# A four-sample kernel on eight cores: one Silu quarter ahead, three residual buffers, and half of a depth-wise convolution on VectorE

## The chip, the cores and the metric

The program runs on all 8 cores of one Trainium2 chip. The batch of 32 samples is split into 4 samples a core, and the cores do not talk to each other. The metric is the device time of the slowest core in microseconds (us).

## What is computed

Each sample is a 96x32x32 block `x`. Four residual layers follow each other, each behind a group norm over groups of three channels:

```
x = x + L0(gn(x))   # attention, 6 heads of 16; q: depth-wise 3x3 convolution, batch norm, 1x1 convolution; k and v: the same with stride 2
x = x + L1(gn(x))   # attention over channels (96x96), softmax, 1x1 convolution
x = x + L2(gn(x))   # state-space layer: xz = W_in x; u = silu(conv3(xin) + b); (dt, B, C) = W_x u; dt = softplus(W_dt dt + b)
                    #   h[t] = exp(dt A) h[t-1] + dt u B;  y = h C + u D;  out = W_out (y * silu(z)),  16 states, 192 channels, 1024 steps
x = x + L3(gn(x))   # pooled centres, similarity of tokens and centres, arg max, aggregation, 1x1 convolution
```

## The kernel before

A channel or a token is a partition, the 1024 positions lie along the free axis, and most tiles are 512 of them wide (a half). All is float32 but for the three-part bf16 splits of Q, K and B.

The work of one sample is written as six lanes, which are Python generators that issue one or a few instructions for each letter of a table: **F** (`first_*`: norm g0, the q convolution as nine accumulating matmuls for each half, L528, the k and v taps on GpSimd, L749 and L764), **A** (`second_*`: 24 score maxima, the exponentials P, L657, the row sums and the projection, whose residual is L729), **V** (`late_*` once, then `mid_*`: layer 1, residual `res1` in L1132, norm g2, the eight projections u0_0 to z1_1 into `kept`, Silu, `ranks`, step sizes dt with `abs_relu`, `exp_square`, `logs`, `log1p` L1169), **C** (`scan_*`: 48 tiles a sample; PE spreads B into `bb`, L1563; ScalarE makes the decay `dA`, L1575; VectorE multiplies, L1586, and scans, L1594; GpSimd multiplies by C, L1612), **Y** (`sum_*`: PE sums the tiles in `yb`, L1657, VectorE gates, L1667) and **B** (`back_*`: layer 3). The string `ORDER` holds, for each engine, the letters in the order in which its queue is written. K is a warm matmul on zeros (L1643), whose result is not used. So each queue's order is fixed, and an instruction waits behind the one ahead of it.

In sample 0 `kept` applies Silu to each of the eight projections as it leaves PSUM, and the exponentials P of sample 1's attention stand between them in ScalarE's queue. Silu and Exp are in different tables. Later samples keep all eight parts plain and run one block of Silu over them behind one table load.

There are two buffers `xres` for the input of layer 3, and one buffer `xc` for its output, which the next sample may write only when the store has landed (`dve.wait_ge(stored, s * 16)`). The term u D is added by GpSimd to the last product of each of the four tile groups (L1619), ahead of the last sum of that group.

## Time and profile before

| what | us |
|---|---|
| median of 3 runs | 884.39 (883.62 to 885.76) |
| the profiled execution, its own time | 885.25 |
| span of its slowest core (core 7) | 883.5 |
| busy in it: PE, VectorE (DVE), ScalarE (ACT), GpSimd (POOL) | 754.5, 621.7, 472.1, 388.6 |

The span is the time from the first to the last instruction of a core. PE's busy time holds the warm matmuls. PEclk is the granted TensorE clock as a share of full speed, and a releaser is what an engine's idle time ended with.

### The profile page before, as it was taken

Reading aid. Unit: us, or ns where it says so; the run is one execution under the profiler, and the core shown is the slowest. Engines: PE = TensorE matmul, PEld = TensorE weight load, DVE = VectorE, ACT = ScalarE, POOL = GpSimd, SP = SyncE. Lnnn points to the kernel's source line nnn. Section 1 sums busy time; section 2 is a strip of 40 time slices with the busy share of each in tenths; the row PEclk is TensorE's granted clock in tenths of the full one; section 3 lists DMA queues with packets and bytes.
Section 4 is the critical chain, followed back from the end, with each engine's and each line's share of the span. In section 5 each row is a group of like instructions: output and inputs, shape, how many; then the busy total and the mean of one; then the engine's idle time right before and its main releaser. Section 6 shows DMA issues by size and latency. Waiting matters only on the chain.

```text
span 883.5 us, 8572 instructions; the slowest of 8 cores (868.2 to 883.5 us)
## 1 busy us (share of the span) xinstructions
PE 754.5 (85%) x2712; PEld 325.8 (37%) x2712; DVE 621.7 (70%) x993; ACT 472.1 (53%) x754; POOL 388.6 (44%) x353
## 2 busy tenths in 40 slices
PE   6988888978898798897997998989969977969797
PEld 2443233322343243233543543324424423424344
DVE  3145065015869799998678898997995799899543
ACT  2013713899533279866544597683547844443141
POOL 3450010004693335855745338563543585557102
PEclk9999988989999799998899998997979999989999
DMA  6041500121236625242127151432312433333000
GB/s 155 9 94 35 65 4 19 23 72 37 70 80 130 139 74 132 46 153 82 60 75 153 32 116 35 153 107 81 92 66 67 97 101 118 107 100 96 19 1 18
DMA packets 36645, 68.73 MB, mean 78 GB/s; under 512 B 3088, under 2 KB 5776, under 8 KB 36472
## 3 DMA queue, kind: packets, MB, share of 16 engines
q1 hardware_dynamic: 36600, 68.19, 30.0%
q8 instruction: 21, 0.34, 0.2%
q14 instruction: 24, 0.20, 0.1%
HBM read 60.43 MB, written 7.60 MB: 77 GB/s over the span
## 4 chain that ended last, share of the span: by engine, by line
PE 34%; DVE 29%; ACT 17%; issue 8%; DMA 5%; POOL 4%; SPq 1%; DVEq 0%; POOLq 0%; ACTq 0%
DVE h L1594 13%; DVE bb L1586 7%; PE yb L1657 6%; PE w L528 5%; PE yb L1643 4%; PE v L884 3%; ACT P L657 3%; DMA Q<-q_parts 2%; PE w L585 2%; PE bb L1563 2%; DVE P L709 2%; POOL hc L1612 2%; PE w L591 1%; PE bb L528 1%; ACT dA L1575 1%
## 5 line engine op out<-in xcount | busy, mean ns | idle before, releaser
L1612 POOL TENSOR_TENSOR hc<-h,cx 128x512 f32<-128x512 f32 x192 | 239.3, 1251 | 242.7 <-DVE h L1594 134.6
L1657 PE MATMUL yb<-hc,w_early 128*128 128x512 f32 x384 | 209.6, 650 | 21.9 <-POOL hc L1612 15.1
L1575 ACT ACTIVATE dA<-dt_first,neg_a 128x512 f32<-128x512 f32 x128 | 91.3, 720 | 99.7 <-DVE h L1594 99.3
L1594 DVE TENSOR_TENSOR_SCAN h<-dA,h,bb 128x512 f32<-128x512 f32 x96 | 122.3, 1274 | 14.1 <-POOL hc L1612 6.7
L1594 DVE TENSOR_TENSOR_SCAN h<-dA,bb 128x512 f32<-128x512 f32 x96 | 116.7, 1216 | 17.1 <-ACT dA L1575 9.1
L1643 PE MATMUL yb<-zero 128*128 128x512 bf16 x405 | 105.7, 403 | 6.7 <-POOL cubic_bias L1831 6.7
L1657 PEld LDWEIGHTS yb<-hc,w_early 128*128 128x128 f32 x384 | 70.7, 202 | 91.0 <-POOL hc L1612 39.2
L1563 PE MATMUL bb<-bcs,sel 128*128 128x512 bf16 x192 | 76.6, 405 | 28.8 <-DVE h L1594 27.8
L1586 DVE TENSOR_TENSOR bb<-bb,dtu_first 128x512 f32<-128x512 f32 x128 | 87.2, 681 | 16.5 <-PE bb L1563 16.5
L1575 ACT ACTIVATE dA<-dt,neg_a 128x512 f32<-128x512 f32 x64 | 45.6, 719 | 39.2 <-DVE h L1594 38.7
L709 DVE TENSOR_REDUCE P<-w 128x2 f32<-128x512 f32 x84 | 53.9, 679 | 16.4 <-PE w L557 15.8
L1643 PEld LDWEIGHTS yb<-zero 128*128 128x128 bf16 x405 | 41.0, 104 | 60.6 <-issue 19.1
L657 ACT ACTIVATE P<-w 128x512 f32<-128x512 f32 x80 | 47.7, 597 | 23.5 <-PE w L591 23.0
L1563 PEld LDWEIGHTS bb<-bcs,sel 128*128 128x128 bf16 x192 | 19.9, 104 | 91.9 <-DVE h L1594 65.4
L528 PE MATMUL w<-xpad,taps_q 96*96 96x512 f32 x108 | 50.7, 611 | 0.8 <-ACT xpad L482 0.8
L591 PE MATMUL w<-Q,K 99*128 99x512 bf16 x80 | 31.8, 398 | 18.0 <-ACT P L657 14.8
L884 PE MATMUL v<-g,win_taps 96*128 96x512 f32 x90 | 45.6, 633 | 0.0
L1586 DVE TENSOR_TENSOR bb<-bb,dtu 128x512 f32<-128x512 f32 x64 | 43.5, 680 | 0.8 <-PE bb L1563 0.6
L557 PE MATMUL w<-K,Q 96*128 96x256 bf16 x168 | 30.1, 292 | 9.7 <-DMA Q<-q_parts 5.9
L749 POOL TENSOR_TENSOR kv_work<-xpad,taps_kv 96x256 f32<-96x256 f32 x36 | 22.2, 620 | 35.9 <-ACT xpad L482 34.1
L772 POOL TENSOR_TENSOR o<-o,P 128x512 f32<-128x512 f32 x12 | 14.9, 1265 | 52.4 <-ACT P L673 52.4
L729 DVE SCALAR_TENSOR_TENSOR xin<-w,w_early,xin 96x1024 f32<-96x1024 f32 x4 | 5.1, 1280 | 41.2 <-PE w L616 41.2
(414 smaller groups left out, 1183.3 us busy)
## 6 DMA issues: line engine op xcount, KB each, us to landing
cx<-c_rows SPq DMA_DIRECT2D x192, 256.0 KB
...
```

What stands on the lines that cost most here:

```text
L528: i = nc.tensor.matmul(q[0:C, half * HT:(half + 1) * HT], taps[:, tap, :], xp3[:, a:a + 16, b:b + W], start=(tap == 0), stop=(tap == 8))
L591: nc.tensor.matmul(banks[n % len(banks)], K[:, hd, kt * 128:(kt + 1) * 128], Q[:, hd, half * HT:(half + 1) * HT], start=True, stop=True).t ...
L657: nc.scalar.activation(P[n % PBUF], banks[n % len(banks)], ACT.Exp).then_inc(at.act.done(f"P{n}"), 1)
L709: nc.vector.tensor_reduce(neg[:, 2 * j:2 * j + 2], MAX_BANKS[s][j % len(MAX_BANKS[s])].rearrange("q (n k) -> q n k", n=2), axis=X, op=ALU. ...
L884: i = nc.tensor.matmul(MID_PLACE[s][part], win[:, tap, i2 * 128:(i2 + 1) * 128], g2[:, tap + c.start:tap + c.stop], start=(tap == 0), stop ...
L1563: nc.tensor.matmul(bb[:, columns(n % 2)], rows, bcs[p][:, columns(half)], start=True, stop=True).then_inc(sc.pe.done(f"b{n}"), 1)
L1575: nc.scalar.activation(dA[n % DBUF][:, :], dt[p][i2][:, columns(half)], ACT.Exp, scale=neg_a[:, k:k + 1]).then_inc(sc.act.done(f"decay{n}" ...
L1586: nc.vector.tensor_tensor(product, product, dtu[p][i2][:, columns(half)], ALU.mult).then_inc(sc.dve.done(f"in{n}"), 1)
L1594: nc.vector.tensor_tensor_scan(state_window(n), dA[n % DBUF][:, :], product, carried(n) if half else 0.0, op0=ALU.mult, op1=ALU.add).then_ ...
L1612: nc.gpsimd.tensor_tensor(hc[n % HCBUF][:, :], state_window(n), cx[n % CBUF][:, :], ALU.mult).then_inc(sc.pool.done(f"hc{n}"), 1)
L1643: nc.tensor.matmul(yb[:, :], zero[:, 0:1].broadcast_to([128, 128]), zero[:, 0:1].broadcast_to([128, HT]), start=not sums["open"], stop=not ...
L1657: nc.tensor.matmul(yb[:, :], ident, hc[n % HCBUF][:, :], start=n in GROUP_START, stop=n in GROUP_END).then_inc(ys.pe.done(f"sum{n}"), 1)
```

## The change

Four things are changed, and the whole table `ORDER` is written anew for them; it has 443 warm matmuls where it had 405.

1. In sample 0 only u0_0 and u1_0 (the first half of u) go through Silu at once, between one load of Silu's table and one of the Ln and Exp table. The other six parts are kept plain, `ranks(0)`, dt0 and its logarithm come ahead of the z parts, and a new `silu` block handles the rest, before `ranks(1)`.
2. `xres` has three buffers, layer 3 writes its result in place, and `xc` is gone. The pooling of layer 3 (`cols`, `rows`) now reads the residual ahead of the norm's last steps, and `pooled` applies the norm to the 64 means.
3. u D is added to the product three tiles ahead of each group's end (`SKIP_AT`).
4. For samples 0 and 1 VectorE makes the nine depth-wise taps of the second half of q into one 96x512 tile (lines 705 and 708 of the changed file), and PE applies the 1x1 convolution with one matmul (its line 533) in place of nine. Sample 0's input is loaded ahead of the weights.

```diff
+SKIP_AT = tuple(n - 3 for n in GROUP_END)
...
-        "FFFVFFFFFFFFFFFAFAFAAAAAAAAAAAAAAAAAAAAAAAAAAAAAVVVVVVVVVVVAAVVAAAAVVVAAVVVAVAVAVVAAVAVAVVVVAVVAVAVAVVAAVAAVVVVAVVAVVCAV"
+        "FFFVFFFFFFFFFFFAFAFAAAAAAAAAAAAAAAAAAAAAAAAAAAAAVVVVVVVVVVAAVVVAAAAVVVAAVVAAAVAAVVVAVVAVVAVVAAVAVVACCCVCVAVAAVCAVCCVVAVV"
...
+        depth = [hc[s][0:C, :] for s in range(FIRST_IN_SCAN + 1)]
+        q_point = hc[FIRST_IN_SCAN + 1][0:C, 0:C]
...
-        xc = sb("xc", [C, T])
...
+                if half and apart:
+                    yield from keys_values()
+                    pe.wait_ge(depth_dve.sem, depth_dve.number(s, "tap8"))
+                    i = nc.tensor.matmul(q[0:C, HT:T], q_point, depth[s], start=True, stop=True)
+                    break
...
-                    if half and tap == KV_TAP and apart:
-                        yield from keys_values()
...
+            if s <= FIRST_IN_SCAN:
+                dve.wait_ge(pr.act.sem, pr.act.number(s, "g0out"))
+                dve.wait_ge(made_dve, MADE_TAPS)
+                for tap in range(9):
+                    window = xp3[:, 16 + tap // 3:32 + tap // 3, tap % 3:tap % 3 + W]
+                    into = depth[s].rearrange("c (h w) -> c h w", w=W)
+                    if tap == 0:
+                        i = nc.vector.tensor_scalar(into, window, wt["qdw"][:, 0:1], None, ALU.mult)
+                    else:
+                        dve.wait_ge(depth_dve.sem, depth_dve.number(s, f"tap{tap - 1}"))
+                        i = nc.vector.scalar_tensor_tensor(into, window, wt["qdw"][:, tap:tap + 1], into, op0=ALU.mult, op1=ALU.add)
+                    i.then_inc(depth_dve.done(f"tap{tap}"), 1)
+                    yield
...
-                pe.wait_ge(in_act.sem, in_act.number(s, "u1_1"))
-                yield from ranks(1)
-                yield from steps_of_time(0, in_act, "u0_1")
-                yield from project("z0_0")
-                yield from project("z1_0", (dbc_act, "dbc1"))
+                yield from steps_of_time(0, dbc_act, "dbc0")
+                yield from project("z0_0", (in_act, "u0_1"))
+                yield from project("z1_0", (in_act, "u1_1"))
...
-                yield from steps_of_time(1, cubic_dve, "cubic0")
-                yield from steps_of_time(2, in_act, "z0_1")
-                yield from steps_of_time(3, cubic_dve, "cubic1")
+                pe.wait_ge(in_act.sem, in_act.number(s, "z0_1"))
+                pe.wait_ge(silu_act.sem, silu_act.number(s, "u1"))
+                yield from ranks(1)
+                yield from steps_of_time(1, in_act, "z1_1")
+                yield from steps_of_time(2, cubic_dve, "cubic0")
+                yield from steps_of_time(3, dbc_act, "dbc1")
...
+                pe.wait_ge(silu_act.sem, silu_act.number(s, "u1"))
...
-                function = ACT.Silu if is_first(s) else ACT.Identity if part[0] == "u" else ACT.Copy
...
+            def silu(c):
+                nc.scalar.preload_act_table_set(SILU)
+                act.wait_ge(in_act.sem, in_act.number(s, IN_PARTS[-1]))
+                for n, tile, c in (("u0", u[0], c), ("u1", u[1], c), ("z0", sz[p][0], slice(0, T)), ("z1", sz[p][1], slice(0, T))):
+                    nc.scalar.activation(tile[:, c], tile[:, c], ACT.Silu).then_inc(silu_act.done(n), 1)
+                nc.scalar.preload_act_table_set(LN_EXP)
+                yield
...
+                act.wait_ge(in_pe.sem, in_pe.number(s, "u1_0"))
...
-                yield from kept("u0_0")
-                yield from kept("u1_0")
+                for i2, part in enumerate(("u0_0", "u1_0")):
+                    nc.scalar.activation(u[i2][:, columns(0)], MID_PLACE[s][part], ACT.Silu,
+                                         bias=wt["convb"][:, i2:i2 + 1]).then_inc(in_act.done(part), 1)
+                nc.scalar.preload_act_table_set(LN_EXP)
+                yield
...
-                yield from ranks(1)
...
-                for part in IN_PARTS[4:]:
-                    yield from kept(part)
-                nc.scalar.preload_act_table_set(LN_EXP)
...
+                for part in IN_PARTS[4:]:
+                    yield from kept(part)
+                yield from silu(columns(1))
+                yield from ranks(1)
...
-                nc.scalar.preload_act_table_set(SILU)
-                act.wait_ge(in_act.sem, in_act.number(s, IN_PARTS[-1]))
-                for n, tile in (("u0", u[0]), ("u1", u[1]), ("z0", sz[p][0]), ("z1", sz[p][1])):
-                    nc.scalar.activation(tile[:, :], tile[:, :], ACT.Silu).then_inc(silu_act.done(n), 1)
-                nc.scalar.preload_act_table_set(LN_EXP)
-                yield
+                yield from silu(slice(0, T))
...
-            if s >= 2:
-                dve.wait_ge(ba.dve.sem, ba.dve.number(s - 2, "res21"))
...
+            if s >= 3:
+                dve.wait_ge(stored, (s - 2) * 16)
...
-            if not is_first(s):
-                dve.wait_ge(stored, s * 16)
+            xc = xres[s % 3]
...
-                nc.vector.tensor_tensor(xc[:, c], ps[half][0:C, :], xres[p][:, c], ALU.add).then_inc(ba.dve.done(f"res2{half}"), 1)
+                nc.vector.tensor_tensor(xc[:, c], ps[half][0:C, :], xres[s % 3][:, c], ALU.add).then_inc(ba.dve.done(f"res2{half}"), 1)
...
+            nc.vector.tensor_reduce(cols, xc[:, :].rearrange("c (n j) -> c n j", j=4), axis=X, op=ALU.add).then_inc(ba.dve.done("cols"), 1)
+            yield
+            dve.wait_ge(ba.dve.sem, ba.dve.number(s, "cols"))
+            for a in range(2):
+                for b in range(2):
+                    i = nc.vector.tensor_reduce(rows[:, (2 * a + b) * 16:(2 * a + b + 1) * 16].rearrange("c (m q) -> c m q", q=4),
+                                                cols.rearrange("c (a m i b q) -> c a b m q i", a=2, m=4, i=4, b=2)[:, a, b],
+                                                axis=X, op=ALU.add)
+                i.then_inc(ba.dve.done(f"rows{a}"), 1)
+            yield
+            dve.wait_ge(ba.dve.sem, ba.dve.number(s, "rows1"))
+            nc.vector.tensor_scalar(rows[:, :], rows[:, :], 1.0 / 16.0, None, ALU.mult).then_inc(ba.dve.done("mean"), 1)
+            yield
...
-            dve.wait_ge(ba.act.sem, ba.act.number(s, "g3out"))
-            nc.vector.tensor_reduce(cols, g3[0:C, :].rearrange("c (n j) -> c n j", j=4), axis=X, op=ALU.add).then_inc(ba.dve.done("cols"), 1)
-            yield
-            dve.wait_ge(ba.dve.sem, ba.dve.number(s, "cols"))
-            nc.vector.tensor_reduce(rows[:, :], cols.rearrange("c (a i b) -> c a b i", i=4, b=4), axis=X, op=ALU.add).then_inc(ba.dve.done("rows"), 1)
-            yield
-            dve.wait_ge(ba.dve.sem, ba.dve.number(s, "rows"))
-            nc.vector.tensor_scalar(xp[0:C, :], rows[:, :], 1.0 / 16.0, None, ALU.mult).then_inc(ba.dve.done("pooled"), 1)
+            dve.wait_ge(ba.dve.sem, ba.dve.number(s, "g3shift"))
+            nc.vector.tensor_scalar(xp[0:C, :], rows[:, :], gnb[:, 24:25], gnb[:, 19:20], ALU.mult, ALU.add).then_inc(ba.dve.done("pooled"), 1)
...
-                if n in GROUP_END:
+                if n in SKIP_AT:
...
+            nc.vector.tensor_scalar(q_point, wt["qpw"], bn["q"][:, 4:5], None, ALU.mult)
...
+            sp.dma_start(xin[0][:, :], xd[0]).then_inc(x_loaded[0], 16)
...
-            sp.dma_start(xin[0][:, :], xd[0]).then_inc(x_loaded[0], 16)
...
```

ScalarE, from the norm g2 of sample 0. Before (P are the exponentials of sample 1's attention, u the projections, `low` and `bcs` the ranks):

```order
L1050 ACT_TABLE_LOAD
L994 ACTIVATE u<-v,w_late 128x512
L657 ACT_TABLE_LOAD
L657 ACTIVATE P<-w 128x512
L994 ACT_TABLE_LOAD
L994 ACTIVATE u<-v,w_late 128x512
L657 ACT_TABLE_LOAD
L657 ACTIVATE P<-w 128x512
L994 ACT_TABLE_LOAD
L994 ACTIVATE u<-bk,w_late 128x512
L657 ACT_TABLE_LOAD
L657 ACTIVATE P<-w 128x512
```

Now:

```order
L1081 ACT_TABLE_LOAD
L1083 ACTIVATE u<-v,w_late 128x512 x2
L1085 ACT_TABLE_LOAD
L664 ACTIVATE P<-w 128x512
L669 ACTIVATE o<-w 128x512
L1015 ACTIVATE u<-bk,w_late 128x512
L1034 ACTIVATE low<-v 128x512
L1037 ACTIVATE bcs<-low 128x512
L664 ACTIVATE P<-w 128x512
L1015 ACTIVATE u<-v,w_late 128x512
L1052 ACTIVATE sz<-v,w_late 128x512
L664 ACTIVATE P<-w 128x512
```

The loads between the exponentials are gone: four stand ahead of the first decay `dA` where there were 17, and ten ahead of the end of sample 1's row sums where there were 21. The projection u0_1 is now a plain copy behind the second load.

PE, the end of sample 0's convolution. Before:

```order
L528 MATMUL w<-xpad,taps_q 96x512 x3
L1700 MATMUL v<-w_early,cos 128x96
L528 MATMUL w<-xpad,taps_q 96x512 x8
L512 MATMUL bk<-dkv,w_early 96x256
L514 MATMUL bk<-w_early,dkv 128x96 x2
L528 MATMUL w<-xpad,taps_q 96x512 x3
L1643 MATMUL yb<-zero 128x512 x28
L430 MATMUL bk<-gna,w_early 96x1
L431 MATMUL bk<-gna,w_early 96x1
```

Now (`hc` holds the nine taps and the 1x1 weights):

```order
L537 MATMUL w<-xpad,taps_q 96x512 x4
L1678 MATMUL yb<-zero 128x512 x8
L1735 MATMUL v<-w_early,cos 128x96
L1678 MATMUL yb<-zero 128x512 x29
L516 MATMUL bk<-dkv,w_early 96x256
L518 MATMUL bk<-w_early,dkv 128x96 x2
L533 MATMUL w<-hc 96x512
L1678 MATMUL yb<-zero 128x512 x27
L434 MATMUL bk<-gna,w_early 96x1
```

Nine matmuls of the second half are one, which stands behind k and v, and 37 warm matmuls stand between the first half and k and v.

VectorE in sample 1, behind the norm g0 and around the first maxima (L730 is the maxima). These rows are new but for the reductions, ahead of which nothing stood between the norm and them:

```order
L705 TENSOR_SCALAR hc<-xpad,w_early 96x512
L708 SCALAR_TENSOR_TENSOR hc<-xpad,w_early,hc 96x512 x5
L730 TENSOR_REDUCE P<-w 128x2 x2
L730 TENSOR_REDUCE P<-v 128x2 x2
```

Six of the nine taps stand ahead of the 24 maxima, and three behind them.

## Rows read from the trace of the kernel before

**Rows 1.** The cores: span and mean granted clock.
```profile
core 1: 868.2 us, clock 0.951
...
core 7: 883.5 us, clock 0.935
```
**Rows 2.** ScalarE's table loads, 154 to 223 us: busy us, mean ns, idle before.
```profile
L657 ACT ACT_TABLE_LOAD x7 | 9.0, 1283 | 0.1
L994 ACT ACT_TABLE_LOAD x3 | 3.8, 1283 | 0.1
L996 ACT ACT_TABLE_LOAD x3 | 3.8, 1283 | 0.1
```
**Rows 3.** Timeline of ScalarE: start us, us, what.
```profile
157.85 1.28 ACT L657 ACT_TABLE_LOAD   x1
159.15 0.60 ACT L657 ACTIVATE P<-w 128x512 f32<-128x512 f32 x1
```
**Rows 4.** Timeline of the opening, engines PE, ACT, POOL and PE.
```profile
6.73 9.16 PE L1643 MATMUL yb<-zero 128*128 128x512 bf16 x32 [6.73 <-POOL cubic_bias L1831]
...
18.96 1.25 ACT L482 ACTIVATE xpad<-xin,gna 96x1024 f32<-96x1024 f32 x1 [1.01 <-DVE gna L474]
...
31.09 1.58 POOL L764 TENSOR_TENSOR dkv<-kv_work,dkv 96x256 f32<-96x256 f32 x2
...
38.82 2.74 PE L528 MATMUL w<-xpad,taps_q 96*96 96x512 f32 x6
41.40 6.29 PE L1643 MATMUL yb<-zero 128*128 128x512 bf16 x28
```
**Rows 5.** Timeline of the maxima and of PE behind them.
```profile
59.45 1.29 DVE L709 TENSOR_REDUCE P<-w 128x2 f32<-128x512 f32 x2 [8.55 <-PE w L557]
...
77.14 1.04 PE L569 MATMUL w<-w_early,P 128*18 128x128 f32 x8
```
**Rows 6.** Line 1169 on VectorE: min, median and max ns, first and last start.
```profile
L1169 DVE SCALAR_TENSOR_TENSOR dtu<-dtu,y x8: 976/1584/1766, 213.5 to 705.1; 128x512 f32<-128x512 f32 x8
L1169 DVE SCALAR_TENSOR_TENSOR sz<-sz,y x2: 676/684/691, 196.1 to 212.9; 128x512 f32<-128x512 f32 x2
```
**Rows 7.** Timeline of VectorE: first scan, sample 1's residual, end of sample 0's scan.
```profile
204.84 1.22 DVE L1594 TENSOR_TENSOR_SCAN h<-dA,bb 128x512 f32<-128x512 f32 x1 [2.10 <-ACT dA L1575]
...
229.49 1.28 DVE L729 SCALAR_TENSOR_TENSOR xin<-w,w_early,xin 96x1024 f32<-96x1024 f32 x1 [0.17 <-PE w L616]
...
364.72 1.28 DVE L1594 TENSOR_TENSOR_SCAN h<-dA,h,bb 128x512 f32<-128x512 f32 x1
366.73 1.22 DVE L1594 TENSOR_TENSOR_SCAN h<-dA,bb 128x512 f32<-128x512 f32 x1
```
**Rows 8.** Groups of ScalarE: Silu over a whole tile.
```profile
L1075 ACT ACTIVATE u<-u 128x1024 f32<-128x1024 f32 x6 | 6.0, 1049 | 0.0
```
**Rows 9.** Stretches: length, busy PE, PEld, DVE, ACT, POOL, PEclk, DMA share, GB/s.
```profile
154.00:205.00 51.00, 42.58 (x131) 13.55 (x131) 6.38 (x9) 47.77 (x63) 3.03 (x2) 0.93 0.20 41
205.00:224.00 19.00, 15.60 (x60) 5.58 (x56) 10.45 (x12) 18.91 (x27) 11.91 (x10) 1.00 0.14 43
224.00:367.00 143.00, 123.76 (x391) 50.38 (x390) 125.36 (x183) 80.85 (x132) 80.25 (x75) 0.95 0.41 100
367.00:547.00 180.00, 158.78 (x559) 72.83 (x559) 150.67 (x233) 111.91 (x182) 98.05 (x86) 0.91 0.35 87
547.00:707.00 160.00, 141.85 (x487) 62.68 (x486) 134.59 (x203) 103.04 (x166) 82.91 (x65) 0.93 0.32 95
707.00:819.00 112.00, 89.21 (x281) 37.79 (x280) 106.31 (x141) 48.97 (x77) 72.44 (x57) 0.92 0.33 102
```
**Rows 10.** Line 1619 on POOL: min, median and max ns.
```profile
L1619 POOL TENSOR_TENSOR hc<-hc,y x16: 1259/1267/1276, 261.5 to 820.8; 128x512 f32<-128x512 f32 x16
```
**Rows 11.** Timeline of VectorE in the tail.
```profile
829.67 1.28 DVE L1425 TENSOR_TENSOR xc<-v,xres 96x512 f32<-96x512 f32 x2 [4.66 <-DMA out<-xc]
...
837.13 1.22 DVE L1436 TENSOR_REDUCE sim<-g 96x256 f32<-96x1024 f32 x1 [1.58 <-ACT g L482]
```

112 lines of the change are left out of this document (57 added, 55 removed).

## Prediction

> **What bounds the kernel now.** I read the cores first. They run the same program and finish between 868.2 us at a granted TensorE clock of 0.951 and 883.5 us at 0.935 [rows 1]: the reader is to see that the time follows the clock, 15.3 us for 0.016. Then the table of stretches, cut at the events of sample 0 [rows 9]. From 154 to 205 us, between the norm g2 of sample 0 and its first scan, ScalarE is busy 47.8 of 51.0 us and VectorE 6.4: one engine holds everything. From 205 to 224 us ScalarE is still busy 18.9 of 19.0. From 224 us on VectorE is the fullest engine (125.4 of 143, 150.7 of 180, 134.6 of 160 and 106.3 of 112 us), with PE close to it or above it, warm matmuls included (123.8, 158.8, 141.9, 89.2). So there are three regimes: a chain of small steps ahead of 154 us, ScalarE alone to 224 us, and VectorE with PE after it. Third, ScalarE's groups of the second regime: 13 table loads stand before the exponentials P (7) and the projections (3 and 3) [rows 2]. Each takes 1.28 us, and the next function starts 1.30 us after the load began [rows 3]. Last, VectorE's timeline: the first scan starts at 204.84, sample 1's attention ends with its residual at 229.49, and sample 0's last scan tile starts at 364.72 [rows 7], six tiles having run before 229.49.
>
> **The change part by part, opening.** The input xpad of the convolution begins at 18.96 us, and 32 warm matmuls stand ahead of the norm's first matmul, 9.16 us [rows 4]. The new queue has 12 there, so 20 x 0.286 = 5.7 us can go, but the weights are loaded second and the taps' weights stand between the norm's steps on VectorE. Bounds -5.7 and 0; I take the middle, -2.9. The convolution then ends at 38.82 + 2.74 = 41.56, which is 22.6 us behind the start of xpad [rows 4]. Of these, 1.3 us pass until xpad is written and 18 taps at 2.74 / 3 = 0.91 us make 16.4, which leaves 4.9 us for k and v, the set-up matmuls and stretches at a lower clock. In the new queue stand nine taps (8.2), 37 warm matmuls at 6.29 / 28 = 0.225 us (8.3) and one q matmul (0.9), besides the same 1.3 and at most the same 4.9: 23.6 us, or 22.3 where no stretch is slow. So the move of nine taps to VectorE buys nothing to speak of here (bounds -0.3 and +1.0, I take 0), not the 8 x 0.91 = 7.3 us of the matmuls removed: the floor is PE's own queue.
>
> GpSimd's k and v taps run beside it; they end at 31.09 + 1.58 = 32.67, 12.5 us behind the end of xpad [rows 4]. VectorE's eight chained taps with a tensor input of their own are 96x512. The nearest row is line 1169: 0.68 us alone, but 1.58 (0.98 to 1.77) where GpSimd works beside it [rows 6]. Nine taps are so 6.2 to 14.2 us, with 5.5 us of set-up work between them, and each may hold GpSimd for its own 0.5 to 0.7 us: GpSimd's chain then ends 12.5 + 9 x 0.55 = 17.5 us behind xpad, inside the 19 to 20 us at which PE comes to k and v. Both are covered by the 37 warm matmuls; at the worst VectorE's end (14.2 + 5.5 = 19.7) just fits or costs 1. The rule of the Trainium skill, GPSIMD Engine Reference, Specifications, says the same against this change: GpSimd shares its SBUF interfaces with VectorE and contends with instructions that have two SBUF inputs. By that rule, the trace agrees (1.58 against 0.68 us), all taps run at the long duration.
>
> In sample 1 VectorE had 8.55 us idle ahead of the maxima [rows 5], and six taps go there (4.1 to 9.5 us), three behind the maxima (2 to 4.7 us, the three-part split of the maxima between them). PE's transposes at 77.14 waited for the last q taps [rows 5], which are now one matmul. The two cancel within 0.5 us. The attention of sample 0 is thus 2.9 us earlier, call it 3 (bounds -6 and +1).
>
> **The Silu quarter.** Of the 17 loads between g2 and the first `dA` four stay: 13 x 1.28 = 16.7 us go. The copies and Silus of the z parts and of u1_1's partner, with some of the P between them, move behind the first scan too: of 47.8 us busy, 16.7 go as loads, and some 6 to 10 us as ten to sixteen functions of 0.6 us each [rows 3] (five of the P, the second ranks, two z parts, and what dt1 to dt3 had done by then). Against that stand waits of about 1 us more for PE, whose projections now alternate with scores. -22 us from g2 to the first scan, with the bounds -16.7 (the loads alone) and -27 (all that moves). First scan: 204.8 - 3 - 22 = 180 us.
>
> **From there to sample 1's residual.** ScalarE loads ten tables where it loaded 21: -11 x 1.28 = -14.1. It gets a second pass for the six parts: two halves of u at 0.6 and two whole z at 1.05 [rows 8], +3.3. Ten more decays come ahead of the row sums, +10 x 0.6 = +6.0. Sum -4.8, with the opening -7.8, of which I take -7: the residual at 222. But by then 17 scan tiles are done and not six. A tile costs VectorE 2.0 us (364.72 to 366.73) [rows 7].
>
> **To the end of sample 0's scan.** The residual comes 7 us earlier, and of VectorE's 125 us of work behind it some 11 x 2.0 = 22 go. If VectorE alone set the pace the next sample's scan would begin 29 us earlier; if layer 1 and 2 of sample 1, which start from that residual, set it, 7 us. VectorE is 88% busy there [rows 9], and nearly all other lanes stand at the same letters at tile 48 in both tables, so that this one time carries to the end. I take -20.
>
> **The rest.** From tile 48 to the last scan the new table has the same work: 0, with +-8 for another order. The tail: res2 no longer waits 4.66 us for the store [rows 11]; its matmuls end near 828.7, so -1.3 is left. u D leaves the last product's path, -1.27 [rows 10]. The pooling (1.22 us for the first step [rows 11], with four small reductions about 2.3) now stands ahead of the norm's last steps, where only 1.1 us were idle: +1.3, and -0.6 for the centres that no longer wait for it. -1.9, I take -2.
>
> **Sum.** -20 - 2 = -22 against the profiled execution's 885.25: 863.3. The median of the runs is 0.9 lower, so 862.4; I say 862.
>
> **Rivals.**
> - *Sample 1's layers set the pace.* Its norm g1 to step sizes is a chain through all engines; for it stands that PE is 87% busy from 224 to 367 us [rows 9], against it that this share holds the B products and the sums of the eleven tiles that now come earlier. The gain is then the residual's 7 us and the tail's 2: 876.
> - *Table loads cost more than their row.* The Trainium skill, ScalarE: Activation LUTs, What ACT_TABLE_LOAD costs, adds a drain of about 1.38 us to each switch, which would add 11 x 1.38 = 15 us of gain, 847. Against it: the next function starts 1.30 us after the load [rows 3]. As a mechanism of this kernel (a flush hidden in the functions around a load) the time would be 885.25 - 22 - 15 = 848.
> - *The clock takes it back, slower.* The stretches behind 224 us run at 0.91 to 0.95 where the engine is full, against 1.00 from 205 to 224 [rows 9]. The new table packs the same PE work, and 38 more warm matmuls, into less time. The cores price the clock at 15.3 / 0.016 = 0.96 us for each 0.001 [rows 1]. The gain of 22 us is gone at a clock of 0.935 - 0.023 = 0.912; at 0.90 the kernel takes 863 + 33 = 896. For it: the second stretch already has 0.91. Against it: 14 us of PE's taps are gone.
> - *The edit does little.* If P's loads came back in another place nothing would be gained; the new queue shows four and ten loads, so 2 in 100 at most.
>
> **How the numbers follow.** Forecast 0.63, its own range 854 to 871 (the bounds of the Silu part, -5 and +6, and of the later order, +-8). Sample 1's layers 0.17 (872 to 881). Longer loads 0.05. Clock 0.10, of which 0.07 end slower and 0.03 within 0.3%. Little effect 0.05: 0.01 the same, 0.01 slower, the rest a few us faster. A difference under 0.3% is what a measurement of this kernel can't tell from none. Faster 0.88, same 0.04, slower 0.08. The range 850 to 879 leaves the clock's end, the longer loads and the outermost of the second case out.
>
> **What would show it.** First scan near 180 us and 17 tiles ahead of sample 1's residual near 222; ten table loads in ScalarE from g2 to there; VectorE's taps at 1.0 to 1.7 us and the q matmul at 37 to 39 us; tile 48 at 345 us and from there to the last scan 453 us as before. A first scan behind 190 would break the Silu step, tile 48 at 358 would be the first rival, and a mean clock under 0.92 the third. The prediction is wrong if the scan starts early and VectorE's idle time reappears before tile 48.

## The result and the profile after

| | before | changed |
|---|---|---|
| median of the runs, us | 885.1 | 874.4 |
| ratio to before | 1 | 0.9882 (0.9845 to 0.9919) |
| slowest core of the profiled execution, us | 883.5 | 872.5 |
| granted clock, mean over the cores | 0.939 | 0.937 |

The change is faster by 1.2%, some 10.5 us; 22 were forecast, so a little more than half of the gain is missing. The changed kernel was profiled twice; in the first profile one die was 1.2% slower at a lower clock, so single rows come from it and means over the cores from the second, which ended at 0.9874 (0.9851 to 0.9898) of before.

> The changed kernel itself, on the same chip as the next ones, to compare them with it. Ratio to before 0.986 to 0.990; residuals of sample 0 at 120 and 150.5 us, first scan at 187, sample 1's residual at 233, tile 48 at 357 (means over the cores).

The page and the list of cores of the changed kernel, to be read beside [rows 1]:

```profile
span 872.5 us, 8611 instructions; the slowest of 8 cores (854.0 to 872.5 us)
...
PE 760.1 (87%) x2718; PEld 322.8 (37%) x2718; DVE 634.8 (73%) x1028; ACT 458.9 (53%) x747; POOL 392.4 (45%) x353
```
```profile
core 1: 854.0 us, clock 0.958
...
core 4: 872.5 us, clock 0.932
```

The table of stretches of core 4, cut at its own events (the columns are those of [rows 9]): second residual of sample 0, first scan, residual of sample 1's attention, tile 48, tile 96, tile 144, last scan.

```profile
151.00:188.00 37.00, 34.12 (x111) 11.82 (x110) 8.56 (x20) 26.47 (x42) 2.52 (x2) 0.93 0.23 46
188.00:235.00 47.00, 44.51 (x134) 14.33 (x132) 35.63 (x40) 42.78 (x63) 27.71 (x22) 0.93 0.32 90
235.00:361.00 126.00, 109.35 (x352) 45.70 (x351) 103.98 (x159) 69.00 (x113) 65.23 (x63) 0.95 0.39 92
361.00:539.00 178.00, 164.62 (x587) 72.32 (x591) 150.56 (x242) 114.07 (x190) 97.88 (x88) 0.92 0.37 93
539.00:703.00 164.00, 144.97 (x472) 61.80 (x465) 131.31 (x204) 102.33 (x165) 81.44 (x65) 0.91 0.32 88
703.00:813.00 110.00, 89.40 (x312) 37.57 (x311) 107.31 (x153) 48.54 (x76) 73.35 (x58) 1.00 0.38 103
```

The first line is the one to look at. The kernel before, between the same two events (core 7):

```profile
146.00:205.00 59.00, 48.91 (x157) 15.53 (x157) 10.99 (x24) 52.83 (x72) 3.03 (x2) 0.91 0.20 42
```

Ahead of the first scan ScalarE was busy 52.8 of 59 us; now it is 26.5 of 37, and TensorE, which was busy 48.9 of 59, is busy 34.1 of 37. The fullest engine there has changed.

Where the time went, as the start of each event, mean over the eight cores (us). "q done" is the start of ScalarE's copy of q, which waits for the convolution; "tail" runs from the last scan to the end.

| event | before | changed | difference | forecast |
|---|---|---|---|---|
| xpad of sample 0 | 18.9 | 16.4 | -2.5 | -2.9 |
| q done behind xpad | 22.2 | 24.5 | +2.3 | 0 |
| first residual of sample 0 | 117.7 | 119.8 | +2.1 | -3 |
| from it to the second residual | 27.9 | 30.4 | +2.5 | 0 |
| from there to the first scan | 60.0 | 36.6 | -23.4 | -22 |
| residual of sample 1's attention | 230.3 | 232.9 | +2.6 | -7 |
| from there to tile 48 | 135.6 | 123.2 | -12.4 | -13 |
| from tile 48 to the last scan | 447.2 | 447.7 | +0.4 | 0 |
| tail | 64.7 | 60.8 | -3.9 | -2 |
| sum of tile 48 and what follows | | | -13.2 | -22 |

Nearly the whole shortfall, 9.6 us, is there at sample 1's residual. It has three parts: 5.1 us up to the first residual (+2.1 where -3 was forecast), 2.5 us between the two residuals of sample 0, and 2.1 us from the second residual to sample 1's, where 4 were to be gained and 1.9 were (84.6 to 82.8 us). The mean over the cores fell by 13.2 us in these two executions, the slowest core by less, as it now ends 8.0 to 8.6 us behind the mean of its cores where it ended 7.0 to 7.9 behind it.

The opening, in the timelines of TensorE, VectorE, ScalarE and GpSimd (first profile, core 4; beside [rows 4]):

```profile
6.81 5.30 PE L1678 MATMUL yb<-zero 128*128 128x512 bf16 x12 [6.81 <-DMA w_early<-in_early]
...
17.99 6.23 PE L537 MATMUL w<-xpad,taps_q 96*96 96x512 f32 x10 [2.57 <-ACT xpad L486]
...
27.45 6.50 PE L537 MATMUL w<-xpad,taps_q 96*96 96x512 f32 x8
33.78 1.91 PE L1678 MATMUL yb<-zero 128*128 128x512 bf16 x8
...
35.62 6.51 PE L1678 MATMUL yb<-zero 128*128 128x512 bf16 x29
41.97 0.59 PE L516 MATMUL bk<-dkv,w_early 96*96 96x256 f32 x2
```
```profile
13.48 2.24 DVE L1761 TENSOR_SCALAR taps_q<-w_early,bn_q 96x96 f32<-96x96 f32 x9
...
15.71 0.20 DVE L467 TENSOR_SCALAR gna<-gna 96x1 f32<-96x1 f32 x1
...
18.49 4.06 DVE L708 SCALAR_TENSOR_TENSOR hc<-xpad,w_early,hc 96x512 f32<-96x512 f32 x4
...
36.00 2.31 DVE L708 SCALAR_TENSOR_TENSOR hc<-xpad,w_early,hc 96x512 f32<-96x512 f32 x3
```
```profile
16.68 1.25 ACT L486 ACTIVATE xpad<-xin,gna 96x1024 f32<-96x1024 f32 x1 [2.50 <-DVE gna L478]
```
```profile
21.96 1.17 POOL L785 TENSOR_TENSOR dkv<-kv_work,dkv 96x256 f32<-96x256 f32 x1
...
32.04 1.58 POOL L785 TENSOR_TENSOR dkv<-kv_work,dkv 96x256 f32<-96x256 f32 x2
```

The statistics are ready earlier, but nine instructions that make the taps' weights (2.24 us) now stand ahead of the norm's last steps on VectorE. ScalarE waits for them 2.50 us, TensorE stands idle 2.57 us, and its nine taps, 18 instructions, take 12.7 us where the forecast had 8.2. VectorE has its nine taps at 38.3 and GpSimd its own at 33.6, but k and v begin at 41.97, behind 29 warm matmuls.

Core 4 is not the usual case. Q is done 27.2 us behind xpad there. On 12 of the 16 cores of the two profiles it is done after 23.9 us, on the other four after 27.2 to 28.9. The usual core has the same slow first ten instructions and a fast second eight (core 1):

```profile
17.72 6.23 PE L537 MATMUL w<-xpad,taps_q 96*96 96x512 f32 x10 [2.56 <-ACT xpad L486]
...
26.69 3.67 PE L537 MATMUL w<-xpad,taps_q 96*96 96x512 f32 x8
```

The granted clock, in four stretches of core 4:

```profile
20.00:24.00 4.00, 4.00 (x7) 1.28 (x5) 3.93 (x6) 0.00 (x0) 3.84 (x4) 0.63 0.00 0
24.00:28.00 4.00, 4.00 (x34) 3.68 (x34) 2.09 (x3) 0.00 (x0) 3.84 (x6) 0.79 0.01 4
28.00:32.00 4.00, 4.00 (x6) 1.31 (x5) 2.18 (x7) 0.00 (x0) 3.76 (x6) 0.50 0.01 2
32.00:36.00 4.00, 4.00 (x15) 1.61 (x14) 0.18 (x2) 0.00 (x0) 1.49 (x3) 0.85 0.00 0
```

0.50 is the lower of the two levels, 1.2 GHz. Core 1 reads 0.81 and then three times 1.00. In the kernel before the same four stretches read 1.00, 0.99, 0.58 and 1.00 on core 7, with 0.84 us idle ahead of the taps.

ScalarE from the second residual to sample 1's residual (groups, 151 to 235 us):

```profile
L664 ACT ACTIVATE P<-w 128x512 f32<-128x512 f32 x24 | 14.4, 600 | 11.6 <-PE w L598 11.3
```

The kernel before had 6.0 us idle there. Ten table loads are left, as forecast. From the second residual to sample 1's ScalarE's busy time fell by 5.4 us (74.4 to 69.0, mean over the cores; forecast 4.8), but the stretch got only 1.9 us shorter: ScalarE's idle time rose by 3.5 us, 2.8 of them ahead of the first scan.

The tail, in VectorE's timeline (first profile, core 4; beside [rows 11]):

```profile
812.58 1.27 DVE L1629 TENSOR_TENSOR_SCAN h<-dA,h,bb 128x512 f32<-128x512 f32 x1
814.72 0.69 DVE L1454 TENSOR_TENSOR xres<-v,xres 96x512 f32<-96x512 f32 x1 [0.88 <-PE v L1271]
816.50 0.69 DVE L1702 TENSOR_TENSOR y<-yb,sz 128x512 f32<-128x512 f32 x1 [1.09 <-PE yb L1692]
819.24 0.69 DVE L1454 TENSOR_TENSOR xres<-v,xres 96x512 f32<-96x512 f32 x1 [2.05 <-PE v L1271]
```

The store's wait is gone, and the first half of the output projection stands ahead of the last gate, which the forecast had not seen.

### The profile page after: what moved, and what is told of

The parts are those of the page before. It is cut to its first block, busy times and chain, and to the rows that moved or that the text cites. A ratio compares the mean times of both kernels' runs of the same rounds, so it can differ in the third digit from the quotient of the medians.

```text
span 872.5 us, 8611 instructions; the slowest of 8 cores (854.0 to 872.5 us)
## 1 busy us (share of the span) xinstructions
PE 760.1 (87%) x2718; PEld 322.8 (37%) x2718; DVE 634.8 (73%) x1028; ACT 458.9 (53%) x747; POOL 392.4 (45%) x353
## 4 chain that ended last, share of the span: by engine, by line
PE 39%; DVE 31%; ACT 12%; DMA 6%; issue 6%; POOL 5%; SPq 1%; DVEq 0%; POOLq 0%; ACTq 0%
DVE h L1629 13%; DVE bb L1621 6%; PE yb L1692 6%; PE yb L1678 4%; PE w L537 4%; PE v L905 3%; DVE P L730 3%; DMA Q<-q_parts 3%; DMA q_parts<-P 2%; ACT P L664 2%; PE w L592 2%; PE v L928 2%; PE w L564 2%; ACT dA L1610 2%; POOL hc L1647 2%
## 5 line engine op out<-in xcount | busy, mean ns | idle before, releaser
L1678 PE MATMUL yb<-zero 128*128 128x512 bf16 x443 | 113.9, 397 | 6.8 <-DMA w_early<-in_early 6.8
L1621 DVE TENSOR_TENSOR bb<-bb,dtu_first 128x512 f32<-128x512 f32 x128 | 87.2, 681 | 26.5 <-PE bb L1598 22.4
L1678 PEld LDWEIGHTS yb<-zero 128*128 128x128 bf16 x443 | 44.7, 103 | 64.0 <-issue 17.9
L730 DVE TENSOR_REDUCE P<-w 128x2 f32<-128x512 f32 x84 | 53.9, 679 | 13.8 <-PE w L564 13.6
L664 ACT ACTIVATE P<-w 128x512 f32<-128x512 f32 x80 | 47.8, 597 | 30.7 <-PE w L598 30.1
L537 PE MATMUL w<-xpad,taps_q 96*96 96x512 f32 x90 | 44.4, 649 | 4.1 <-ACT xpad L486 4.1
L770 POOL TENSOR_TENSOR kv_work<-xpad,taps_kv 96x256 f32<-96x256 f32 x36 | 24.7, 691 | 37.3 <-ACT xpad L486 35.5
```

Of the source, the lines that this page charges most:

```text
L537: i = nc.tensor.matmul(q[0:C, half * HT:(half + 1) * HT], taps[:, tap, :], xp3[:, a:a + 16, b:b + W], start=(tap == 0), stop=(tap == 8))
L664: nc.scalar.activation(P[n % PBUF], banks[n % len(banks)], ACT.Exp).then_inc(at.act.done(f"P{n}"), 1)
L730: nc.vector.tensor_reduce(neg[:, 2 * j:2 * j + 2], MAX_BANKS[s][j % len(MAX_BANKS[s])].rearrange("q (n k) -> q n k", n=2), axis=X, op=ALU. ...
L1621: nc.vector.tensor_tensor(product, product, dtu[p][i2][:, columns(half)], ALU.mult).then_inc(sc.dve.done(f"in{n}"), 1)
L1678: nc.tensor.matmul(yb[:, :], zero[:, 0:1].broadcast_to([128, 128]), zero[:, 0:1].broadcast_to([128, HT]), start=not sums["open"], stop=not ...
```

## The experiments

An edit of the order is shown by the letters of TensorE's queue (F first stage, A attention, V middle, C scan, Y sum, B back, K warm matmul; K*29 stands for 29 letters K). Code is shown shortened, and other lines that go with an edit are left out. The columns are means over the cores of one profiled execution, as above; the ratio is that of the device times of several executions.

| kernel | q done behind xpad | first residual | second | first scan | sample 1's residual | tile 48 | ratio (interval) |
|---|---|---|---|---|---|---|---|
| before | 22.2 | 117.7 | 145.7 | 205.7 | 230.3 | 365.9 | 1 |
| changed, again | 24.5 | 119.8 | 150.2 | 186.7 | 232.9 | 356.2 | 0.9874 (0.9851 to 0.9898) |
| e1 old opening | 22.2 | 118.3 | 148.3 | 185.2 | 231.3 | 356.2 | 0.9838 (0.9818 to 0.9858) |
| e2 before, new opening | 27.0 | 121.7 | 149.7 | 210.5 | 235.3 | 370.0 | 1.0033 (1.0011 to 1.0055) |
| e4 taps on TensorE | 24.5 | 117.5 | 147.6 | 184.8 | 230.9 | 355.0 | 0.9850 (0.9829 to 0.9870) |
| e5 32 warm, taps on VectorE | 24.3 | 121.9 | 152.5 | 188.9 | 235.0 | 358.1 | 0.9885 (0.9860 to 0.9911) |
| e6 e4 and ten warm | 22.2 | 116.2 | 146.2 | 183.1 | 229.4 | 352.5 | 0.9812 (0.9787 to 0.9838) |
| e8 e6, old layer 1 | 21.8 | 115.1 | 146.3 | 182.8 | 228.6 | 352.4 | 0.9816 (0.9789 to 0.9842) |
| e10 e6, six warm fewer | 21.6 | 115.1 | 145.2 | 182.2 | 228.5 | 353.1 | 0.9796 (0.9762 to 0.9830) |
| e15 fitted warm, taps on VectorE | 20.1 | 114.3 | 144.9 | 181.7 | 228.3 | 351.9 | 0.9819 (0.9795 to 0.9844) |

How far can a column be trusted? Seven profiles here share the changed opening to the letter (two of the changed kernel, and e7, e9, e11, e12, e13). Their means of "q done" run from 23.9 to 26.4 us and their first residuals from 118.4 to 121.4, since 40 of their 56 cores have q done at 23.9 and 16 at 27.2 to 28.9. A difference of a microsecond in the first two columns is not shown by one profile; the later intervals, up to sample 1's residual, agree to half a microsecond where the work is the same.

### The opening: undone, alone, and in parts

e1 takes the loads, the taps and the first 120 us of both orders from the kernel before, e2 puts the new ones into it:

```diff
-    "pe": changed[:228] + changed[228:]
+    "pe": before[:221] + changed[228:]     # e1; e2: changed[:228] + before[221:]
```

> The changed kernel with the first 120 us as in the kernel before: weights loaded ahead of x, 32 warm matmuls ahead of the first norm, all 18 taps of q of samples 0 and 1 on TensorE, and the orders of TensorE and VectorE up to sample 0's first residual taken from the kernel before; the rest (Silu quarter, three residual buffers, tail) as changed. Theory O (the forecast's gain went in the opening, whose delay passes on to the end): residuals of sample 0 back at 118 and 145.5 us, first scan at 205.5 - 23 = 182, sample 1's residual at 228 to 229, tile 48 at 352, total 5 us under the changed kernel: 869 (ratio to before 0.982). Rival M (the later orders absorb any shift of the opening): the opening is 5 us earlier too, but tile 48 stays at 357 and the total at 874 (0.988).

> The kernel before with nothing but the changed opening: x loaded first, 12 warm matmuls, half of q's taps of samples 0 and 1 on VectorE, both orders up to sample 0's first residual from the changed kernel. Theory O: residuals at 120.6 and 150.6 instead of 118.0 and 145.5 and the end 5 us later, 890 (1.006). Rival M: the end where it was, 885 (1.000). The forecast's own step (the opening is 3 us earlier) would give 882 (0.997).

Both point the same way: the new opening costs 3.2 us at the end of the changed kernel (0.9838 against 0.9874) and 2.9 us in the kernel before (bounds 1.0 and 4.9). Theory O has the sign and most of the size. The forecast's -3 is out. e1 also shows that the opening isn't all: sample 1's residual is still 1.0 us later than before.

e4 gives the taps back to TensorE, e5 the old loads and 32 warm matmuls:

```diff
-  FFFFF V FFFF KKKKKKKK V K*29 FF          # nine taps, then k and v, one q matmul
+  F FFF V FFF V FFFFFFFFFFFF K*28 FF       # e4: 18 taps, k and v between them
```

> The changed kernel with x loaded first and 12 warm matmuls as changed, but with all taps of q of samples 0 and 1 on TensorE. Theory W (TensorE's clock falls because only 12 warm matmuls and then an idle stretch of 2.6 us stand ahead of the taps, whoever makes the second half of them): taps at 0.6 to 0.8 us for a pair half instead of 0.46 and sample 0's first residual at 120 to 121, total 873 to 875. Theory V (VectorE's taps and their contention with GpSimd cost the time): residual at 118 - 2.3 = 115.7, second one at 143, total 867 to 869.

> The changed kernel with the loads and the order of the kernel before up to the first xpad (32 warm matmuls ahead of the norm), but with the second half of q's taps of samples 0 and 1 on VectorE as changed. Theory W: clock full through the taps, first residual at 117.5 to 118.5, second at 146, total 869 to 871. Theory V: first residual at 121 to 123 (xpad 2.3 us later than in the changed kernel and the same contention), total 876.

Neither theory passes. In e4 the 18 taps need 24.5 us and not 22.2, as W had it, but the residual is at 117.5, between the two. In e5 the clock is up over the first ten tap instructions (4.53 us, where the changed kernel has 6.23), and q is still only done 24.3 us behind xpad. Even on core 1, the one core of e5 whose clock stays up throughout, it takes 22.2 us, where such a core takes 20.9 in the kernel before: the 29 warm matmuls hold the queue there from 33.79 to 40.13 us. So the queue alone costs 1.3 us. Two causes, then, and two more runs to part them. e6 fills the gap with ten warm matmuls:

```diff
-  KKKKKKKKKKKK FF V KKKKKKKK FFFF
+  KKKKKKKKKKKK FF V KKKKKKKKKKKKKKKKKK FFFF
```

> The changed kernel with all taps of q of samples 0 and 1 on TensorE and ten more warm matmuls in the gap between the first norm's statistics and the first tap (TensorE stood idle there for 2.6 us). Theory W (that gap is what lowers TensorE's clock over the 18 taps, which take 24.6 us from the start of xpad instead of 22.2): the taps end at 16.4 + 22.2 = 38.6 instead of 40.9, first residual at 115.2, total 2.3 us under the kernel with the taps on TensorE and no more warm matmuls: ratio 0.982 to 0.983. Rival: the lower clock comes from elsewhere (the set-up matmuls between the taps), residual at 117.5 and ratio 0.985 as without them.

The gap is shut and the clock stays at its upper level to 24 us (TensorE's timeline, then one line of the stretches, core 4 of e6):

```profile
13.09 4.10 PE L1661 MATMUL yb<-zero 128*128 128x512 bf16 x18
17.39 3.67 PE L532 MATMUL w<-xpad,taps_q 96*96 96x512 f32 x8 [0.20 <-ACT xpad L486]
```
```profile
20.00:24.00 4.00, 4.00 (x36) 3.16 (x35) 0.10 (x1) 0.00 (x0) 3.76 (x6) 1.00 0.02 4
```

The convolution is back at 22.2 us and the total 5.5 us under the changed kernel. Theory W holds for the clock: five of e4's eight cores have q done at 24.3 us or more, and none of the 24 cores of e6, e8 and e10, which have no such gap, is above 22.6. At the end 3.4 us are gained over e4, where 2.3 were forecast, and the two intervals overlap a little. e15 leaves the taps on VectorE and fits the warm matmuls:

```diff
-  V K*8  FFFFFVFFFF K*8 V K*29 FF
+  V K*18 FFFFFVFFFF V K*14 FF
```

> The changed kernel, taps on VectorE as changed, with the warm matmuls of the opening fitted: ten more in the gap ahead of the first tap, and 14 instead of 37 between the ninth tap and k and v, the last set-up transpose ahead of them. Theory K (TensorE's queue, clock and surplus warm matmuls, is what the opening costs, not VectorE's taps): q ends 19.5 to 20.5 us behind the start of xpad instead of 24.5, sample 0's residual at 115 to 116 instead of 119.8, total 4 to 6 us under the changed kernel, ratio 0.981 to 0.983. Rival V (VectorE's and GpSimd's taps hold each other back until 24 us behind xpad): residual at 118 to 119, ratio 0.985 to 0.987.

```profile
30.00 3.00 PE L1678 MATMUL yb<-zero 128*128 128x512 bf16 x13
33.85 0.67 PE L516 MATMUL bk<-dkv,w_early 96*96 96x256 f32 x2 [0.85 <-POOL dkv L785]
```

q is done 20.1 us behind xpad (19.9 to 20.5 on every core), 1.3 or more under every kernel with 18 taps on TensorE (21.4 to 24.5), and TensorE now waits for GpSimd instead of GpSimd's result for TensorE's queue. Theory K holds: VectorE's taps were worth about 2 us at this point (20.1 against 22.2 in e6), and the warm matmuls around them ate that and more. At the end nothing is left of the 2 us: e6 and e15 beat both kernels, and between the two there is nothing to choose.

### Layer 1 of sample 0, and the end of sample 1's attention

> The kernel with the taps on TensorE and ten more warm matmuls, and besides with the orders of TensorE and VectorE of the kernel before from sample 0's first residual through its layer 1 (120 to 150 us), where the changed order puts three more maxima of sample 1 ahead of the norm's steps and the maxima's split ahead of the square root. Theory L (that order costs the 2.4 us between sample 0's two residuals, 30.1 against 28.0): 28 us between the residuals, and 2 us off the total against the kernel without this edit. Rival M (the interval shrinks but what follows waits for sample 1's maxima anyway): residual earlier by 2 us, first scan and total the same within 1 us.

31.2 us between the two residuals and not 28: theory L's forecast falls, and the total is that of e6. The rows say more. The interval follows the table behind the first residual and not the opening: it is 28.0 us in e2 and 30.0 in e1. And the 2 us are two halves. The first is VectorE's order: three more maxima stand ahead of the norm, and its last step comes 9.85 us behind the first residual (121.06 to 130.91, second profile, core 4) where it came 8.66 behind it (118.29 to 126.95, kernel before, core 4). The second is the last matmul group of layer 1, which takes 2.89 us instead of 1.96, behind 1.96 us of idle TensorE instead of 0.74 (TensorE, changed kernel, core 4; then the kernel before, core 7):

```profile
146.85 0.41 PE L878 MATMUL v<-w_late,turn 96*96 96x96 f32 x2 [1.96 <-DVE turn L1156]
...
148.34 2.89 PE L886 MATMUL v<-g,low 96*96 96x512 f32 x4 [0.34 <-ACT low L1003]
```
```profile
142.03 0.41 PE L857 MATMUL v<-w_late,turn 96*96 96x96 f32 x2 [0.74 <-DVE turn L1127]
...
143.52 1.96 PE L865 MATMUL v<-g,low 96*96 96x512 f32 x4 [0.34 <-ACT low L981]
```

The granted clock in the stretch that holds this group is 0.70, and 1.00 in the kernel before:

```profile
148.00:151.00 3.00, 2.66 (x5) 0.84 (x5) 0.00 (x0) 0.25 (x1) 0.00 (x0) 0.70 0.00 0
```
```profile
143.00:146.00 3.00, 2.14 (x6) 0.59 (x5) 0.48 (x1) 0.25 (x1) 0.00 (x0) 1.00 0.05 12
```

e8 does bring the norm's last step back to 8.65 us. But TensorE then stands idle 2.82 us ahead of the same matmuls, the clock over the last group is 0.50, and the group takes 3.30 us. The edit gave back the first half and paid more for the second. No run fills that gap alone.

e10 takes six of 32 warm matmuls out ahead of the last output projection:

> The kernel with all taps on TensorE and ten more warm matmuls in the first gap, and 26 instead of 32 warm matmuls ahead of the last output projection of sample 1's attention, which stood behind them on TensorE's queue until 229.56 while the first product of GpSimd for it was written at 228.1. Expected: sample 1's residual 1.3 us earlier (228.1 instead of 229.4) and, if a shift there passes to the end like the opening's, the total 1 to 1.5 us under it: ratio 0.980. Rival: GpSimd's second and third product (3.7 us for three) are what the projection waits for, residual as before, ratio 0.981.

Sample 1's residual is 113.3 us behind the first one of sample 0, in e6 113.2: the rival holds. TensorE stands idle 1.09 us ahead of the projection, and GpSimd's product ends that wait. The ratio is that of e6 within its interval.

### Who holds the stretch from the second residual to sample 1's

Three kernels leave work out, each on one engine. e7 and e12:

```diff
-  nc.tensor.matmul(yb[:, :], ident, hc[n % HCBUF][:, :], ...)
+  if s == 0 and 0 < n < 15: i = nc.tensor.matmul(yb[:, :], zero..., zero..., start=False, stop=False)   # e7
-  nc.scalar.activation(dA[n % DBUF][:, :], ...)
+  nc.scalar.activation(dA[n % DBUF][:, 0:few], ...)      # e12: few = 64 for tiles 3 to 15 of sample 0
```

> The changed kernel in which the sums of tiles 1 to 14 of sample 0 are left out: in the place of each fp32 identity matmul (two passes, 1.1 us) stands one warm matmul (0.22 us) with the same wait, so that TensorE has 14 x 0.9 = 12.5 us less to do between the first scan and sample 1's residual, and every other engine the same work. Theory P (TensorE is now what sample 1's scores wait for, so that ScalarE's freed time turns into waiting): ScalarE's idle time before P falls from 11.6 to 6 or less, sample 1's residual comes 4 to 6 us earlier (228) and the total falls by 2 to 6 us. Rival Q (the residual is set by ScalarE's and GpSimd's own chain, reciprocals and step sizes in one queue): residual at 233 within 1 us, total unchanged.

> The changed kernel in which the decays of tiles 3 to 15 of sample 0 are computed on 64 of 512 columns (the rest of each buffer keeps older values): 13 x 0.5 = 6 us less of ScalarE's work between the first scan and sample 1's residual, the same for every other engine. Theory A (behind the first scan ScalarE, 41 of 46 us busy, sets sample 1's residual): residual 4 to 6 us earlier (227 to 229), total 4 to 6 us less. Rival P (TensorE or the chain from scores to products sets it): residual at 233 within 1 us.

e11 leaves out work ahead of the first scan:

```diff
-  for tap in range(3): matmul(MID_PLACE[s][part], win[:, tap, ...], ...)
+  for tap in range(3): if s or tap == 0: matmul(...)
```

> The changed kernel in which the second and third tap of the four u projections of sample 0 are left out, 8 fp32 matmuls of 0.94 us, 7.5 us of TensorE's work between 151 and 187 us; every other engine has the same work. Theory E (ahead of the first scan TensorE, 33 of 36 us busy, is what sample 1's scores wait for, and ScalarE idles 10 us there, which it must make up behind the first scan): first scan 3 to 7 us earlier (180 to 184), sample 1's residual 4 to 6 us earlier (227 to 229), total 5 us less. Rival Q (the residual is set by other queues): residual at 233 within 1 us even if the first scan is earlier.

| behind the second residual | first scan | sample 1's residual | ratio (interval) |
|---|---|---|---|
| changed, again | 36.6 | 82.8 | 0.9874 (0.9851 to 0.9898) |
| e7: 14 sums fewer on TensorE, behind the first scan | 36.5 | 82.3 | 0.9897 (0.9873 to 0.9922) |
| e12: ScalarE 5 us less, behind it | 36.7 | 80.7 | 0.9841 (0.9801 to 0.9882) |
| e11: eight matmuls fewer on TensorE, ahead of it | 31.6 | 77.2 | 0.9818 (0.9784 to 0.9852) |

TensorE's work behind the first scan is worth 0.5 us there and nothing at the end, and theory P falls, with the reserve that TensorE was only 5.4 us less busy from 187 to 233 us (38.1 against 43.5), at a clock of 0.89 against 0.93. ScalarE's is worth two fifths of what is taken away (19 decays took 8.2 and not 13.0 us), less than theory A had, and the gain at the end, 2.9 us, is within the intervals. TensorE's ahead of the first scan is worth 5.5 us at sample 1's residual, and 5 at the end; TensorE's busy time there fell by 5.8 us (33.2 to 27.3, means) and not by the 7.5 expected. The groups of ScalarE, 146 to 233 us, of e7 and e11, to be read beside the 11.6 us idle above:

```profile
L664 ACT ACTIVATE P<-w 128x512 f32<-128x512 f32 x24 | 14.4, 598 | 10.3 <-PE w L598 10.2
```
```profile
L664 ACT ACTIVATE P<-w 128x512 f32<-128x512 f32 x24 | 14.4, 599 | 9.7 <-PE w L598 9.7
```

And the stretches of e11 (core 4), from the second residual to the first scan and from there to sample 1's residual, to be read beside 34.1 and 26.5 of 37 above:

```profile
152.60:184.30 31.70, 27.67 (x94) 8.55 (x93) 8.59 (x21) 25.95 (x42) 2.53 (x2) 0.92 0.24 43
184.30:230.00 45.70, 42.65 (x131) 13.98 (x132) 35.32 (x39) 42.55 (x63) 27.62 (x22) 0.96 0.35 100
```

ScalarE's work ahead of the first scan is the same 26 us, and its idle time there falls from 10.5 to 5.8 us. So the 13 loads that left ScalarE uncovered TensorE, whose fp32 projections stand between sample 1's scores; ScalarE waits there and makes the rest up behind the first scan, where it is busy 42.6 of 45.7 us.

### The addition of u times D, and the tail

e13 puts the addition back onto the last product of each quarter, e14 moves it in the kernel before, and nothing else. e9 is e13 with the first half of the last output projection behind the last gate again.

```diff
-SKIP_AT = tuple(n - 3 for n in GROUP_END)
+SKIP_AT = GROUP_END                            # e13, e9
-  Y C B Y BB YY BB                             # TensorE's queue at the end
+  Y C B YYY BBBB                               # e9
```

> The changed kernel with two things of the tail undone: u times D is added to the last product of each quarter again (four places, the last of them ahead of the last gate), and the output projection of the first half of sample 3 with its residual stands behind the last gate again, not ahead of it. The buffers, the missing wait for the store and the moved pooling stay as changed. Theory T (these two carry most of what the tail gained): from the last scan to the end 60.8 + 1.3 + 1.9 = 64.0 us, total 3.2 us more than the changed kernel, ratio 0.991. Rival S (the tail's gain is that of the missing store wait and the pooling): 61 to 62 us, ratio 0.988.

> The changed kernel with u times D added to the last product of each quarter again (four places in each sample), every order as changed. Theory U (the addition on the last product holds GpSimd, TensorE's sum and the gate at each quarter's end, sixteen times, and the new tables were laid out without it): from tile 48 to the last scan 453 us instead of 447.6, tail 62.1, total 6 to 8 us more than the changed kernel, ratio 0.995 to 0.996. Rival T (the 6 us come with the older tail's order, not with the addition): 448 us, ratio 0.989.

> The kernel before with nothing changed but that u times D is added to the fourth product from the end of each quarter. Theory U: from tile 48 to the last scan up to 5 us less than 447.2, the tail 1.3 less, total 3 to 6 us less, ratio 0.993 to 0.997; then half of what the whole change gained is this part. Rival V (the old tables had room for the addition at the quarter's end and nothing waits): 447 us, only the tail 1.3 less, ratio 0.998 to 0.999.

| | tile 48 to the last scan | tail | ratio (interval) |
|---|---|---|---|
| changed, again | 447.7 | 60.8 | 0.9874 (0.9851 to 0.9898) |
| e13 addition late | 453.8 | 61.6 | 0.9918 (0.9898 to 0.9938) |
| e9 and the old tail | 453.1 | 63.5 | 0.9974 (0.9949 to 0.9999) |
| before | 447.2 | 64.7 | 1 |
| e14 before, addition early | 461.0 | 63.8 | 1.0238 (1.0215 to 1.0260) |

e14 was expected to gain 3 to 6 us and lost 21: 13.8 of them stand in the first column, and another 10.5 came ahead of tile 48 (146.1 us from sample 1's residual, before 135.6). Both ways of putting the addition where a table was not made for it cost time, and the waits for the added product say where (who waited for line 1654, core 4, in the second profile of the changed kernel and in e13; and for lines 1619 and 1620, before and e14; PEld is TensorE's weight load, us and times):

```profile
  PEld yb L1692: 1.7, 4
  PE yb L1692: 0.4, 1
```
```profile
  PEld yb L1692: 18.3, 12
  PE yb L1692: 11.6, 7
```
```profile
  PEld yb L1657: 3.6, 6
  PE yb L1657: 1.3, 3
```
```profile
  PEld yb L1658: 17.4, 10
  PE yb L1658: 13.3, 6
```

2.1 us against 29.9, and 4.9 against 30.7; a weight load and its matmul can wait for the same addition, so a sum is the most that TensorE lost. GpSimd itself stood idle ahead of none of these additions, so it is not ScalarE's product u D that came late. TensorE's order is fixed, and each table comes to the sum when its own addition is done. So theory U is right for the changed kernel in its 6.1 us (the other kernels with the changed order have 444.6 to 449.2 there) and wrong in its second half: the earlier addition is no gain by itself. e9's tail is 1.9 us longer than e13's, the price of the half projection as expected. Its ratio is 5 us above e13's; the profiled execution of e9 was the fastest of its twelve, 878.7 us against a median of 882.7, so the other 3 us can't be looked for in its rows.

## Why the prediction was wrong, step by step

- **Opening, forecast -3 (bounds -6 and +1), measured +2.1.** This is the step that failed, 5.1 of the 9.6 us. xpad came 2.5 us earlier, close to the -2.9 that was only the middle of two bounds. Two terms put at 0 did not hold.
- *The move of nine taps, taken as 0 with PE's queue as the floor, measured +2.3 us at "q done".* The queue was priced well: 23.6 us in the sum, 23.9 on 12 of 16 cores. But the sum stood 1.0 us above its own 22.6 for the kernel before and was still taken as 0, and at equal clock e5 shows 1.3. The rest is the clock: on the other four cores the 18 instructions of the nine taps take up to 0.71 us each and not the 0.46 of the full clock, and q is done after 27.2 to 28.9 us. The forecast priced warm matmuls as filler and not what their absence does: it saw that VectorE makes the taps' weights ahead of the norm's last steps, but not that TensorE then stands idle 2.57 us, after which the clock is 0.63 (core 4) or 0.81 (core 1) over the first taps. e6 and e15 show both halves: 2.3 us for the gap (e4 to e6), and another 2 for the surplus behind it.
- *Sample 1's taps, "the two cancel within 0.5 us", measured +2.2 us from "q done" to the first residual (76.7 to 78.9).* Over all profiles it is less: 78.4 us on average with the taps on VectorE (ten profiles, 77.7 to 78.9) and 77.1 with them on TensorE (seven, 76.6 to 77.7), so 1.3 us.
- **VectorE's taps, forecast 1.0 to 1.7 us, GpSimd's chain 17.5 us.** Measured 1.02 (4.06 / 4) beside GpSimd and 0.77 (2.31 / 3) alone; GpSimd's chain took 33.62 - 17.93 = 15.7 us, 12.5 before. The contention is there, but at under a third of the size that line 1169 suggests (0.25 us more against 0.90). The rule of the Trainium skill, GPSIMD Engine Reference, Specifications, that GpSimd contends with VectorE instructions with two SBUF inputs, is borne out by these rows in kind.
- **Layer 1 of sample 0, forecast 0, measured +2.5.** Not in the sum at all. The rows put about half on VectorE's new order (the norm's last step 1.2 us later) and about half on the last matmul group at a clock of 0.70 instead of 1.00 (0.9 us); no run undoes either half alone.
- **The Silu quarter, forecast -22 from g2 to the first scan.** Right: -23.4 from the second residual, with 26.2 us less work on ScalarE (52.7 to 26.5) and 2.8 us more waiting, where "waits of about 1 us more for PE" were forecast. The first scan came at 187 instead of 180, through the steps above.
- **From the second residual to sample 1's, forecast -4 in all, measured -1.9.** Right in ScalarE's work (-5.4, forecast -4.8) and wrong in taking work for time: 3.5 of the 5.4 us came back as waiting. The stretch is held ahead of the first scan by TensorE (e11), behind it partly by ScalarE (e12), and not by the eleven tiles' sums (e7). The residual, with 16 tiles ahead of it and not 17, came at 232.9 and not 222.
- **To tile 48, forecast -13 from that residual.** Right in size, -12.4, a value taken between 0 and 22. Ten tiles had moved and not eleven, VectorE's work in the interval fell by 16.9 us (120.5 to 103.6), and its idle time rose by 4.5 (15.2 to 19.6), the sign that the forecast had named against itself. The first rival had tile 48 at 358 and the total at 876, and both were nearly met (356, 874), but by another road: its mechanism would have left this interval at 135.6, and it is 123.2. A shift of the residual does pass on more or less whole: e6 has it 3.5 us earlier and ends 5.5 us earlier, e11 6.7 and 5.
- **From tile 48 to the last scan, forecast 0, measured +0.4.** Right by number only. Without the earlier addition the new order would have been 6 us longer there (e13); the forecast had priced that edit at the tail alone, -1.27. That the two cancelled was luck.
- **Tail, forecast -2, measured -3.9.** The term left out is the half projection ahead of the last gate, 1.9 us (e9). The addition's share was 0.8 and not 1.27, about the spread between kernels with the same tail (60.0 to 61.0).
- **The clock over the whole, third rival.** 0.937 against 0.939: not it. Table loads: ten loads at 1.28 us, and ScalarE's work fell by 5.4 us where their sum had 4.8, so nothing of the second rival's 15 us.

The range 850 to 879 held the 874.4; the forecast of 862 was 12 us off, 9.6 of them at sample 1's residual.
